# A third of the routed experts' weight slabs cast to bf16 in DRAM ahead of their use and loaded by SyncE's queue

### What is the reference?

```python
x = x + attn(layernorm(x), qkv_w, out_w, gate_w, norm_w)
x = x + moe(layernorm(x), ...)

def moe(x):
    gate = xt @ Wr + br
    probs = softmax over the two best of gate + gate_bias, 0 elsewhere   # 7 routed experts
    u  = xt @ Wup[e] + bup[e]                       # 2048 x 2048 each
    g  = silu(u @ Wgate[e] + bgate[e]) * u
    eo = g @ Wdown[e] + bdown[e]
    out = sum over e of probs[:, e] * eo
    su = xt @ Wsu + bsu                             # the shared expert
    out += (silu(su @ Wsg + bsg) * su) @ Wsd + bsd
    return out
```

### What does the change do?

112 of the routed experts' 336 slabs (every third one) get a bf16 copy in DRAM. GpSimd's queue casts them from DRAM to DRAM, with the issues put between its loads of the attention's weights: two behind each of 40 slab loads of the own half, and one at a time behind most loads of the gate and the output projection, eight at the end. Once all 112 casts have landed, SyncE's queue loads those slabs from the copies, without a cast, in their order, each as soon as its slot is free; they get semaphores of their own. GpSimd loads the other slabs as before. SyncE's load of the shared down projection's bias moves in among these loads, into the last routed expert's down projection.

```diff
--- before.py
+++ after.py
@@ -112,6 +112,7 @@
     x2_d = nc.dram_tensor("x2_d", [T, HID], F32).ap()
     xn_d = nc.dram_tensor("xn_d", [T, HID], BF16).ap()
     tab_d = nc.dram_tensor("tab_d", [NE * 1024, 1], F32).ap()
+    pre_d = nc.dram_tensor("pre_d", [16 * NE, 128, 2048], BF16).ap()
     eo_d = [nc.dram_tensor(f"eo_d{n}", [2 * T, 512], F32).ap() for n in range(4)]
     qdF_hh = nc.inline_tensor(qdF_h, "qdF_inl").ap()
     kdP_hh = nc.inline_tensor(kdP_h, "kdP_inl").ap()
@@ -229,7 +230,9 @@
     const_in = sem("const_in")
     x_in = [sem(f"x_in{i}") for i in range(4)]
     slot_in = [sem(f"slot_in{i}") for i in range(len(SLOT))]
+    cast_in = [sem(f"cast_in{i}") for i in range(10)]
     x2_in = sem("x2_in")
+    pre_out = [sem(f"pre_out{i}") for i in range(8)]
     x2_out = sem("x2_out")
     xn_out = [sem("xn_out0"), sem("xn_out1")]
     tab_zero = sem("tab_zero")
@@ -297,16 +300,19 @@
         tail += [(("dn", e, n, q), wdn_h[e, n, q]) for n in range(4) for q in range(4)]
     tail += [(("dn", NE, n, q), wsd_h[n, q]) for n in range(4) for q in range(4)]
     slabs += [(key, src, j % 10) for j, (key, src) in enumerate(tail)]
+    routed = tail[32:32 + 48 * NE]
+    pre = {key: j // 3 for j, (key, _) in enumerate(routed) if j % 3 == 2}
     slot_of = {}
     slab_src = {}
     prior = {}
     turn = {}
+    loads_of = {}
     in_slot = {}
     for key, src, i in slabs:
         slot_of[key] = i
         slab_src[key] = src
         prior[key] = in_slot.get(i)
-        turn[key] = 1 if prior[key] is None else turn[prior[key]] + 1
+        turn[key] = loads_of[i, key in pre] = loads_of.get((i, key in pre), 0) + 1
         in_slot[i] = key
     BLK = [(h, b) for h in range(2) for b in range(4)]
     consts = [(kdP, kdP_hh), (kdO, kdO_hh), (bdv, bdv_hh), (ident_f, ident_f_h), (onesb, onesb_h),
@@ -358,7 +364,7 @@
 
         def slab_ready(slab):
             i = slot_of[slab]
-            t.wait_ge(slot_in[i], 16 * turn[slab])
+            t.wait_ge((cast_in if slab in pre else slot_in)[i], 16 * turn[slab])
             return SLOT[i]
 
         def project(key, slab, rhs, ready=None, shapes=None):
@@ -1135,6 +1141,11 @@
                                      in_=eoS[i][:, :], in_offset=None,
                                      bounds_check=last_pair, oob_is_err=False).then_inc(eo_out[i], 16)
 
+        pre_keys = list(pre)
+
+        def pre_cast(k):
+            g.dma_start(out=pre_d[k], in_=slab_src[pre_keys[k]]).then_inc(pre_out[k % 8], 16)
+
         keys = [key for key, _, _ in slabs]
         for key in keys[:32]:
             load_slab(key)
@@ -1143,15 +1154,24 @@
             if j == 2:
                 wait_full(g, ("vp", 3, 7))
             load_slab(key)
+            if j >= 8:
+                pre_cast(2 * (j - 8))
+                pre_cast(2 * (j - 8) + 1)
         wait_full(g, ("io", 2, 15))
         for m in range(6):
             load_slab(("gate", m))
         for j in range(8):
             load_slab(("out", j // 4, j % 4))
+            pre_cast(80 + j)
         for m in range(6, 16):
             load_slab(("gate", m))
+            pre_cast(82 + m)
         for j in range(8, 16):
             load_slab(("out", j // 4, j % 4))
+            if j < 14:
+                pre_cast(90 + j)
+        for k in range(104, 112):
+            pre_cast(k)
         for j, (key, _) in enumerate(tail):
             if j == 6:
                 g.wait_ge(x2_out, 128)
@@ -1181,7 +1201,8 @@
                     g.dma_start(out=bdnS, in_=bdnT_h).then_inc(bdn_in, 16)
                 if p[1] < NE:
                     scatters(p[1], p[2])
-            load_slab(key)
+            if key not in pre:
+                load_slab(key)
 
     def store_y(s, j):
         n, tc = j // 8, j % 8
@@ -1224,9 +1245,16 @@
             s.dma_start(out=xn_d[tc * 128:(tc + 1) * 128, :], in_=xn[tc % 2][:, :]).then_inc(xn_out[tc % 2], 16)
         s.wait_ge(tab_put, 256)
         s.dma_start(out=tabL[:, :], in_=tab_d.rearrange("(r c) o -> r (c o)", c=128)).then_inc(tab_in, 16)
-        s.wait_ge(g_done, 16 * (NE + 1))
-        for i in (0, 32):
-            s.dma_start(out=bsdF[i:i + 1, :], in_=bsd_h).then_inc(bsd_in, 16)
+        for k in range(8):
+            s.wait_ge(pre_out[k], 16 * 14)
+        for key, k in pre.items():
+            i = slot_of[key]
+            wait_full(s, slab_last[prior[key]])
+            s.dma_start(out=SLOT[i][:, :], in_=pre_d[k]).then_inc(cast_in[i], 16)
+            if key == ("dn", NE - 1, 1, 2):
+                s.wait_ge(g_done, 16 * (NE + 1))
+                for i in (0, 32):
+                    s.dma_start(out=bsdF[i:i + 1, :], in_=bsd_h).then_inc(bsd_in, 16)
         for i in range(8):
             s.wait_ge(eo_out[i], 16 * 4 * NE)
         s.wait_ge(x2_out, 128)
```

### What does the profiler show before the change?

The page is one execution under the profiler, slowest core; times in us unless marked ns, Lnnn a source line. Parts: engine busy times, 40 slices in busy tenths (PEclk is TensorE's granted clock), DMA queues, the critical chain, the costliest instruction groups (busy, mean ns, idle before and its releaser), DMA issues.

```text
span 2725.8 us, 51078 instructions; the slowest of 8 cores (2679.6 to 2725.8 us)
## 1 busy us (share of the span) xinstructions
PE 2449.8 (90%) x18488; PEld 1447.1 (53%) x18509; DVE 698.9 (26%) x1132; ACT 526.2 (19%) x605; POOL 560.9 (21%) x798
## 2 busy tenths in 40 slices
PE   4999999999999979999996594799876999998999
PEld 2454444444444444447854464469555589585433
DVE  4341023323332422010131230231221312303255
ACT  3341111111221031112202203104013023031000
POOL 0000100000100002102144143251341341422400
PEclk8999999999999989999996585589986789999999
DMA  8654643431845277547859969969779789689898
GB/s 196 155 113 76 106 67 66 70 73 17 147 104 134 56 214 79 109 72 129 147 111 155 168 114 166 153 119 173 143 158 170 136 152 178 139 152 168 155 278 253
DMA packets 126153, 366.03 MB, mean 134 GB/s; under 512 B 33119, under 2 KB 33743, under 8 KB 121834
## 3 DMA queue, kind: packets, MB, share of 16 engines
q0 software_dynamic: 98096, 285.43, 61.2%
q1 hardware_dynamic: 27836, 77.34, 8.7%
HBM read 605.90 MB, written 79.73 MB: 252 GB/s over the span
## 4 chain that ended last, share of the span: by engine, by line
PE 78%; DMA 16%; issue 2%; SPq 2%; DVE 1%; ACT 1%; POOL 0%; DVEq 0%; ACTq 0%; POOLq 0%
PE PA L393 18%; PE PD L378 10%; PE PE L378 10%; PE PC L393 7%; PE PD L393 6%; PE PE L411 6%; PE PD L411 6%; PE PE L393 6%; DMA slot<-i_wdn 4%; DMA slot<-i_wgt 4%; PE PT L404 3%; DMA slot<-i_wup 3%; DMA ep<-eo_d 2%; SPq L1204 1%; PE PC L491 1%
## 5 line engine op out<-in xcount | busy, mean ns | idle before, releaser
L393 PE MATMUL PA<-slot,R 128*128 128x0 bf16 (+1 forms) x2272 | 383.6, 288 | 15.3 <-DMA slot<-i_wdn 9.6
L378 PE MATMUL PD<-R,slot 128*128 128x0 bf16 (+1 forms) x3232 | 307.9, 258 | 78.3 <-DMA slot<-i_wgt 32.5
L378 PE MATMUL PE<-R,slot 128*128 128x0 bf16 (+1 forms) x3232 | 306.1, 258 | 51.1 <-DMA slot<-i_wgt 31.2
L378 PEld LDWEIGHTS PD<-R,slot 128*128 128x128 bf16 x3232 | 239.8, 106 | 132.1 <-issue 80.4
L1133 POOL DMA_INDIRECT eo_d<-eoS,dstI x224 | 220.1, 983 | 375.6 <-DVE eoS L966 343.7
L378 PEld LDWEIGHTS PE<-R,slot 128*128 128x128 bf16 x3232 | 237.0, 106 | 109.2 <-issue 60.5
L393 PEld LDWEIGHTS PA<-slot,R 128*128 128x128 bf16 x2272 | 190.0, 100 | 190.4 <-issue 60.9
L960 DVE TENSOR_TENSOR R<-R 128x1024 bf16<-128x1024 bf16 x112 | 77.5, 692 | 621.3 <-ACT R L996 621.3
L393 PE MATMUL PC<-slot,R 128*128 128x0 bf16 (+1 forms) x1104 | 198.7, 296 | 23.9 <-DVE yb L991 10.5
L996 ACT ACTIVATE R<-PD,bupP 128x1024 bf16<-128x1024 f32 x56 | 62.4, 1114 | 686.4 <-PE PD L378 686.3
L966 DVE COPY eoS<-PA 128x512 f32<-128x512 f32 x150 | 102.2, 689 | 268.2 <-PE PA L393 268.2
(11 more groups left out here) (243 smaller groups left out, 2738.9 us busy)
## 6 DMA issues: line engine op xcount, KB each, us to landing
slot<-i_wdn POOLq DMA_DIRECT2D x92, 512.0 KB, 16.5
slot<-i_wup POOLq DMA_DIRECT2D x90, 512.0 KB, 12.2
slot<-i_wgt POOLq DMA_DIRECT2D x88, 512.0 KB, 24.3
ep<-eo_d SPq DMA_DIRECT2D x64, 256.0 KB, 8.9
ring<-i_wgt POOLq DMA_DIRECT2D x24, 512.0 KB, 25.4
ring<-i_wup POOLq DMA_DIRECT2D x22, 512.0 KB, 14.2
ring<-i_wdn POOLq DMA_DIRECT2D x20, 512.0 KB, 20.9
R<-i_xp SPq DMA_DIRECT2D x8, 1024.0 KB, 13.1
```

What stands on the lines that cost most here:

```text
L378: m = t.matmul(dst, w[:, kc * 128:(kc + 1) * 128], mov, start=(kc == 0), stop=(kc == 15))
L393: m = t.matmul(dst, stat(kc), w, start=(kc == 0), stop=(kc == 15 and bias is None))
```

### How fast was the old version?

| | before |
|---|---|
| time, median of 3 runs | 2734.62 us (2731.44 to 2912.82) |
| profiled execution's own time | 2727.38 us |
| its span, slowest core (core 7) | 2725.8 us |
| spans of the eight cores | 2679.6 to 2725.8 us |
| mean granted TensorE clock, core 7 | 0.909 |
| TensorE (PE) busy | 2449.8 us, 90% of the span |
| VectorE, GpSimd, ScalarE busy | 698.9, 560.9, 526.2 us |
| moved by DMA | 366.03 MB, mean 134 GB/s |
| HBM read and written | 605.90 MB and 79.73 MB |
| chain that ended last | PE 78%, DMA 16%, issue 2% |

### What was expected?

The prediction took DMA transfers to set the routed experts' pace: 190 us gained there less 60 us of TensorE waits in the attention, net 130 us, likeliest 2605 us, range 2510 to 2725 us.

### What happened to the run time?

Run time went up by 4.8%.

| | before | after |
|---|---|---|
| time, median | 2733.03 us | 2870.85 us |
| ratio to before | | 1.0483, 95% interval [1.0448, 1.0518] |
| profiled execution: span of the slowest core | 2725.8 us (core 7) | 2857.2 us (core 6) |
| the same, core 7 | 2725.8 us | 2840.1 us |
| HBM read, written | 605.90, 79.73 MB | 664.62, 138.45 MB |

The kernel became 4.8% slower.

What follows compares the result with a forecast made beforehand.

Steps and rivals of the forecast that it cites:

- 190 us gained in the routed experts: Routed experts: stage takes 930 us, 190 less, if the DMA engines stay 0.86 busy with 163 us of DMA work gone.
- 60 us of waits in the attention: Attention: its weight slabs come late behind casts in the same queue, prefetch hiding part; 60 us of TensorE waits.
- The mechanism that the prediction feared: 340 to 960 us: casts at 6 us, 670 us in all, overrun the stage by over 300 us, delaying later slabs.
- 343 us of casts: 112 casts, most of them in 340 to 960 us, each at a casting load's 3.06 us of all DMA engines.
- 611 of 620 us, just full: 340 to 960 us: casts added to about 268 us of DMA work already there fill the stretch.
- its losing case: Writing to DRAM raises a cast to 6 us; kernel ends near 2800 us; slower by over 2% given 0.18.
- 163 us of transfers: Routed experts: 112 slabs, 3.06 us each as casting loads, 1.61 without cast; DMA work falls from 963 to 800 us.
- 755 us at full clock: TensorE, 1400 to 2520 us: 932 busy us at mean clock 0.81 equal about 755 us, so 930 us is allowed.

### Why was the prediction wrong?

It forecast 2605 us with 2510 to 2725 as its range, faster; the change cost 4.8%. The sum was 190 us gained in the routed experts less 60 us of waits in the attention. On core 7 the routed experts gained 65 us and the shared expert, which stands behind the attention, started 176 us late. The mechanism that the prediction feared, casts overrunning the DMA time of the attention, is the one that decided; both terms were mis-sized.

1. **The main cause: a cast from DRAM to DRAM costs 4.6 us of all 16 DMA engines, and 112 of them don't fit where they were put.** The prediction took 3.06 us, the engine time of a casting load into SBUF, and so 343 us of casts: with the 268 us of transfers already between 340 and 960 us, 611 of 620 us, just full. Measured, the casting queue's engine time with 112 casts was 1820 us, and with 8 of them and the same loads 1343 us: 477 / 104 = 4.59 us each, 514 us for all. Of the 4.59 us, 4.20 are the cast's own packets; the rest is that the loads beside the casts took longer. 514 + 268 = 782 us of work in a stretch of 620 us overflows by 162 us; the casts' packets ran on until 1107 us, and the shared expert started 176 us late (1184 instead of 1008 us on core 7). With only eight casts made and all of SyncE's loads kept, it started at 1005 us and the kernel took 0.9753 [0.9701, 0.9806] of the time before.

2. **The waits, put at 60 us, came to 176 us with what followed from them.** The prediction took 60 us for attention weights that come late behind the casts, with the rest hidden by ten slots of prefetch. TensorE stood still 148 us longer between 340 us and the shared expert's start, 130 us of its waits there being for weight loads, and was busy 28 us longer for the same matmuls, at a mean granted clock of 0.88 instead of 0.98; the prediction priced no slower clock behind the waits. Room decides whether there is a delay: half the casts, about 257 us of engine time, fit in the 352 us that were free there. With 56 casts, and the other 56 slabs loaded as before, the shared expert started at 1008 us on core 5, against 1004 before, TensorE showed no gap between 340 and 820 us, and the kernel took 0.9891 [0.9844, 0.9939] of the time before. The jump between 56 and 112 casts is an overflow. That it isn't only GpSimd's queue is seen in SyncE's: its decay tables landed 21.5 us after their issue instead of 5.1. The Trainium skill, DMA: Bandwidth & Descriptors, section "Issuing engines are not separate DMA queues", says that transfers issued by different engines run on the same 16 DMA engines and interleave; that row agrees. The order in GpSimd's queue still bears on who waits in an overflow: the value slabs, behind the casts, took 95.3 us. No run kept 112 casts and put the attention's loads ahead of them.

3. **What sets a cast's price.** The prediction left the write to DRAM unpriced, and put a price of 6 us only into its losing case, at 2800 us. A casting load reads and writes as many bytes as a cast and takes 3.23 us (1668 us of the casting queue before, less 1307 us without those 112 loads and without the eight casts); the cast, whose write goes to DRAM and not to SBUF, takes 4.20 us for its own packets. Writing the copy in rows of 4 KB instead of large packets left the time at 2875.7 us, so the large packets aren't it. By bytes of DRAM read or written the prices roughly agree: a casting load, 1.05 MB, 325 GB/s; a cast, 1.05 MB read and 0.52 written, 375 GB/s by its own packets and 343 by the 4.59 us; a load of a copy, 0.52 MB in 1.64 us (420 us of SyncE's queue after, 237 before), 320 GB/s. The Trainium skill, HBM Reference, section "Specifications (TRN2)", gives about 358 GB/s of HBM bandwidth for each core; by it alone, if reads and writes share it, which the section doesn't say, the estimate for a cast would have been 1.57 MB / 358 GB/s = 4.4 us, between the 4.20 and the 4.59 measured. Whether the DRAM or the engines are the limit at these rates no run here tells.

4. **The total grew.** Casting ahead isn't only moving work: per slab 4.59 + 1.64 us of engine time replaced 3.23, and the slab's DRAM traffic doubled from 1.05 to 2.1 MB. HBM reads and writes each rose by 58.7 MB. It can pay only out of engine time that would lie idle.

5. **The routed gain was a third of the forecast.** The prediction took 163 us of transfers out of a stretch where the engines were 0.86 busy, held that share constant and concluded 190 us. (Its stretch, 1400 to 2520 us, is 1120 of the 1239 us from ScalarE's first eviction of an up result to its last of a gate result, so about a tenth of the 163 us lay outside.) The transfers did go: the engines were 0.85 busy in 1239 us before and 0.76 in 1174 us after, 161 us less. But their share fell, and the stage gained 65 us on core 7 in the changed kernel and 78 with eight casts. Even with all 336 slabs loaded as bf16, and all but eight casts left out, it gained 170 us. The step that failed was reading one average as seven equal experts. Experts 0 and 5 are set by TensorE, which was busy 206 of 209 and 188 of 192 us in them before: with every slab loaded as bf16 they still take 209.1 and 190.4 us from one expert's first up eviction to the next's, as before (208.5 and 192.2). Experts 1, 2 and 4, which wait for loads, gained 17.2, 17.5 and 22.0 us, and with all slabs as bf16 51, 48 and 48.

6. **Busy time times clock was far below what the stage can come down to.** The prediction held that TensorE's routed work needs 755 us at full clock, 932 busy us at a mean granted clock of 0.81, and that this allows 930 us. Over the whole 1239 us from the first up to the last gate eviction the same product is 1057 x 0.84 = 888 us. With hardly a load wait left, that stretch still took 1069 us on core 7; TensorE was busy for 1010 of them, and the clock was 0.92 of 2.4 GHz. Scaled to the prediction's 1120 of 1239 us, an estimate, that is 966 us, so even without load waits TensorE did not allow 930. Busy time in a stage of waits and mixed clocks doesn't show what the stage takes without the waits.

### What carries over to other kernels?

Price a transfer by all the DRAM bytes that it reads and writes, and add up the engine time of every transfer in the stretch that is to take it. In this kernel, work that fitted in idle engine time delayed the next stage by 4 us (56 casts), and work beyond it was paid about one for one (112 casts: 162 us too much, 176 us late). For the gain, look at each repetition of the stage by itself, at TensorE's busy time, its clock and its waits for loads, before a busy share of the whole stage is turned into time: experts whose work for TensorE differs differ in what bounds them.

### What did the runs show of the hardware?

With all eight cores at work, the engine time of the three kinds of slab transfer went roughly by DRAM bytes, 320 to 375 GB/s: a casting load into SBUF 3.23 us, a plain load of a copy by another queue 1.64 us, a cast from DRAM to DRAM 4.20 us for its own packets and 4.59 with the slowing of the loads beside it. Writing the copy in rows of 4 KB gave no gain (1857 us of the casting queue's engine time against 1820). Where TensorE worked without a gap, from 340 to 820 us, its granted clock was 1.00; with 117 us of gaps in the same stretch it was 0.86 and 0.82. And the kernel with 112 casts and 112 loads of the copies lost 5%, while with 56 casts and 56 such loads it gained 1%.
